# Two products of one activation, done as seven block products and fifteen sums

## What was changed

PE, the order of its stages (cut; `three_passes` is as before):

```diff
-            stage_g(0)
+            stage_p("P1")
             stage_l(1)
-            stage_c(1)
-            stage_d(0, [{KT - 1: query}, {0: scores, KT - 1: spread}, {}, {}])
-            stage_d(1)
+            stage_c(1, C_ORDER[1])
+            stage_p("P2", after={2: query, 3: scores})
+            stage_p("P6", after={1: spread})
+            stage_p("P5")
+            stage_p("P3")
+            stage_p("P7")
+            stage_p("P4", closes=False)
             stage_u(0)
-            stage_g(1)
             stage_u(1)
...
+            def stage_p(product, closes=True, after={}):
+
+                pe.wait_ge(product_lo, weights_at[product])
                 for m in range(KT):
...
+                    free_bank(product, m)
+                    for k in range(CK):
+                        if m == 0:
+                            pe.wait_ge(acts_lo, acts_at[product, k])
+                        weights = parts(weights_of[product], slice(None), k, slice(m * P, (m + 1) * P))
+                        last = three_passes(bank[product_banks[product][m]][:, :], weights,
+                                            acts_tile(acts_of[product], k), k == 0, closes and k == CK - 1)
+                    last.then_inc(product_done, 1)
```

DVE, the sums and the order of its list (cut):

```diff
+                nc.vector.tensor_tensor(out, a, b, ALU.subtract).then_inc(t_summed, 1)
...
+                out, a, b, op = {1: (s1, a21, a22, ALU.add), 2: (s2, s1, a11, ALU.subtract),
+                                 3: (s3, a11, a21, ALU.subtract), 4: (s4, a12, s2, ALU.subtract)}[n]
+                nc.vector.tensor_tensor(out[:, :], a[:, :], b[:, :], op).then_inc(s_summed, 1)
...
+            def plus_bank(out, product, m, value, ready):
+
+                dve.wait_ge(product_done, products_to[product] + m + 1)
+                nc.vector.tensor_tensor(out, bank[product_banks[product][m]][:, :], value, ALU.add).then_inc(ready, 1)
...
+            low_weights("P1")
+            low_acts("P2", 1)
+            combine_weights(1)
+            add_x(1, 0)
+            combine_weights(2)
+            low_weights("P2")
             split_lora_a(1)
...
+            add_x(1, 1)
+            split_x1(1, 0)
+            combine_weights(3)
+            add_x(1, 2)
+            split_x1(1, 1)
+            combine_weights(4)
+            add_x(1, 3)
+            split_x1(1, 2)
+            split_x1(1, 3)
+            for c in range(CHUNKS):
+                low_up(c)
+            low_weights("P6")
+            low_weights("P5")
+            split_ax(1)
+            low_weights("P7")
+            sum_of_c(1, 2)
+            low_weights("P4")
+            sum_of_c(1, 0)
+            subtract_tile("T1", 0)
+            subtract_tile("T2", 0)
```

More of the change, by code:

```diff
@@ L91, in adaln_ffn_program @@
     banks_of = {("F", 0): [5, 6, 7, 4], ("C", 0): [5, 6, 7, 5], ("F", 1): [6, 7, 5, 6],
-                ("C", 1): [7, 5, 6, 7], ("D", 0): [5, 6, 7, MISC], ("D", 1): [5, 6, 7, 5]}
-    group_no = {(*g, m): KT * n + m for n, g in enumerate(banks_of) for m in range(KT)}
+                ("C", 1): [7, 5, 6, 7]}
+    C_ORDER = [[0, 1, 2, 3], [2, 0, 3, 1]]
+    group_no = {(kind, h, m): KT * n + (C_ORDER[h].index(m) if kind == "C" else m)
+                for n, (kind, h) in enumerate(banks_of) for m in range(KT)}
     group_bank = sum(banks_of.values(), [])
+    GROUPS = len(group_bank)
     def bank_user_before(g):
@@ L99, in bank_user_before @@
         return users[-1] + 1 if users else 0
-    BASE_BANKS = [0, 1, 2, 4]
-    whole_tiles = [(m, BASE_BANKS[m], 0, HB) for m in range(KT)]
-    out_tiles = [whole_tiles, whole_tiles[:-1] + [(KT - 1, BASE_BANKS[-1], 0, HB // 2), (KT - 1, MISC, HB // 2, HB)]]
+    LOWER, UPPER = [0, 1, 2, 4], [5, 6, 7, MISC]
+    PRODUCTS = ["P1", "P2", "P6", "P5", "P3", "P7", "P4"]
+    product_banks = {"P1": LOWER, "P2": LOWER, "P6": UPPER, "P5": LOWER, "P3": UPPER, "P7": LOWER, "P4": UPPER}
+    products_to = {p: KT * n for n, p in enumerate(PRODUCTS)}
+    WEIGHTS = ["P1", "P2", "P6", "P5", "P7", "P4", "P3"]
+    weights_at = {p: n + 1 for n, p in enumerate(WEIGHTS)}
+    ACTS = [("P1", 0), ("P1", 1), ("P2", 0), ("P2", 1), ("P6", 0), ("P5", 0), ("P6", 1), ("P5", 1),
+            ("P7", 0), ("P7", 1), ("P3", 0), ("P3", 1), ("P4", 0), ("P4", 1)]
+    acts_at = {key: n + 1 for n, key in enumerate(ACTS)}
+    T_SUMS = [("T1", 0), ("T2", 0), ("T1", 1), ("T2", 1), ("T3", 0), ("T3", 1), ("T4", 0), ("T4", 1)]
+    summed_at = {key: n + 1 for n, key in enumerate(T_SUMS)}
+    t_of = {"P5": "T1", "P6": "T2", "P7": "T3", "P4": "T4"}
+    raw_at = {(h, m): KT * h + C_ORDER[h].index(m) + 1 for h in range(HALVES) for m in range(KT)}
+    out_tiles = [[(m, UPPER[m], 0, HB) for m in range(KT)],
+                 [(m, LOWER[m], 0, HB) for m in range(KT - 1)]
+                 + [(KT - 1, LOWER[-1], 0, HB // 2), (KT - 1, UPPER[0], HB // 2, HB)]]
     tiles_before = [0, KT]
@@ L128, in adaln_ffn_program @@
         ident = sb("ident", [P, P])
-        zeros = sb("zeros", [P, TOK])
+        zeros = y_tok[0]
         c_sum = sb("c_sum", [P, KT, B])
@@ L143, in adaln_ffn_program @@
         coeffs = sb("coeffs", [P, KT, B])
-        x_pair = [pair(f"x{i}", [P, KT, S]) for i in range(2)]
+        x_parts = sb("x_parts", [P, 2, 2, KT * S], F32R)
+        x_pair = [tuple(x_parts[:, i, part, :].rearrange("p (k s) -> p k s", k=KT) for part in range(2)) for i in range(2)]
         wd_pair = pair("wd", [P, KT, FEAT])
@@ L157, in adaln_ffn_program, with f32, half_of, by_k @@
         c_pair = pair("c", [P, KT, TOK])
-        c_of, h_of = [c_pair, y_pair], [x1_pair, c_pair]
+        c_raw = [sb(f"c_raw{h}", [P, KT, TOK]) for h in range(HALVES)]
+        h_of = [y_pair, c_pair]
+        def f32(ap):
+            return ap.bitcast(F32)
+        def half_of(two, c):
+            return tuple(part[:, c * CK:(c + 1) * CK, :] for part in two)
+        def by_k(ap):
+            return ap.rearrange("p (k n) -> p k n", k=CK)
+        up0, up1 = (staged[chunk_no["up", 0, c] % STAGES] for c in range(CHUNKS))
+        a21, a22 = (staged[chunk_no["worg", 0, c] % STAGES] for c in range(CHUNKS))
+        a11, a12 = (staged[chunk_no["down", 0, c] % STAGES] for c in range(CHUNKS))
+        s1, s2 = (staged[chunk_no["w0", B - 1, c] % STAGES] for c in range(CHUNKS))
+        s3, s4 = a11, a12
+        raw_weights = {"P1": a11, "P2": a12, "P6": s2, "P5": s1, "P7": s3, "P4": a22, "P3": s4}
+        weights_of = {"P1": half_of(down_pair, 0), "P2": half_of(down_pair, 1), "P6": half_of(worg_pair, 0),
+                      "P5": half_of(worg_pair, 1), "P7": half_of(down_pair, 0),
+                      "P4": (x_parts[:, 0, :, :], x_parts[:, 1, :, :]),
+                      "P3": half_of(w1_pair, 0)}
+        acts_of = {"P1": half_of(c_pair, 0), "P2": half_of(c_pair, 1), "P6": half_of(y_pair, 0),
+                   "P5": half_of(y_pair, 1), "P7": half_of(x1_pair, 0), "P3": half_of(c_pair, 0),
+                   "P4": half_of(x1_pair, 1)}
+        b11, b21, b12, b22 = (half for raw in c_raw for half in (raw[:, 0:CK, :], raw[:, CK:KT, :]))
+        t1, t3, t4 = b11, b12, b21
+        act_tiles = {"P1": [b11[:, k, :] for k in range(CK)], "P2": [b21[:, k, :] for k in range(CK)],
+                     "P3": [b22[:, k, :] for k in range(CK)], "P5": [t1[:, k, :] for k in range(CK)],
+                     "P6": [y_tok[k][:, :] for k in range(CK)], "P7": [t3[:, k, :] for k in range(CK)],
+                     "P4": [t4[:, k, :] for k in range(CK)]}
+        def in_slots(a, b):
+            return [(a, b)[m // 2][:, m % 2 * TOK:(m % 2 + 1) * TOK] for m in range(KT)]
+        p1_sb = in_slots(up0, up1)
+        v_sb, d0_sb, w_sb = p1_sb, in_slots(s1, s2), in_slots(a22, a12)
+        d1_sb = [c_raw[1][:, m, :] for m in range(KT)]
+        total = [v_sb, w_sb]
         lora_a_parts = sb("lora_a_parts", [P, HB // 2, KT, 4, R], F32R)
@@ L192, in adaln_ffn_program @@
         f_hi, f_lo = sem("f_hi"), sem("f_lo")
-        c_hi, c_lo, h_hi = sem("c_hi"), sem("c_lo"), sem("h_hi")
+        c_raw_ready = sem("c_raw_ready")
+        t_summed, acts_hi, acts_lo = sem("t_summed"), sem("acts_hi"), sem("acts_lo")
+        s_summed, product_hi, product_lo = sem("s_summed"), sem("product_hi"), sem("product_lo")
+        up_hi, up_lo = sem("up_hi"), sem("up_lo")
+        product_done = sem("product_done")
+        p1_copied = sem("p1_copied")
+        d0_ready, v_ready, w_ready, d1_ready = sem("d0_ready"), sem("v_ready"), sem("w_ready"), sem("d1_ready")
+        x1_added, p7_added = [sem(f"x1_added{h}") for h in range(HALVES)], [sem(f"p7_added{h}") for h in range(HALVES)]
+        h_hi, h_lo = sem("h_hi"), sem("h_lo")
         lora_a_rounded, lora_a_split = sem("lora_a_rounded"), sem("lora_a_split")
@@ L394, in split_ax, with raw_c @@
                 last.then_inc(ax_rounded, 1)
-            def split_c(h, m):
+            def raw_c(h, m):
                 g = group_no["C", h, m]
-                if m == 0:
+                if raw_at[h, m] == 1:
```

(282 more changed lines are left out.)

32 lines of the change are left out of this document (14 added, 18 removed).

## What the kernel has to compute

```python
x1 = x + ((x @ w0[id].T) @ wd.T + bias0)               # stages A and F
c  = x1 @ w1.T + bias1 + 0.5 * (x1 @ lora_a[label]) @ lora_b.T   # stages L and C
coeffs = softmax((mean_s(c) @ wq.T) @ keys.T / sqrt(128))        # 8 experts of rank 64
base = c @ worg.T                                      # stage G
h = coeffs * (c @ down)                                # stage D, all experts side by side
out = x1 + base + h @ up                               # stage U
```

## Where the time went without the edit

| | before |
|---|---|
| median of 3 runs | 157.65 us (157.4 to 157.77) |
| the profiled execution, its own time | 158.77 us |
| its span in the profile | 157.1 us |
| PE busy | 151.0 us (96%), 788 matmuls |
| DVE busy | 77.3 us (49%), 137 instructions |
| ACT busy | 56.9 us (36%), 108 instructions |
| granted TensorE clock | 1.0 of full speed in all 40 slices |

### One profiled run, no edit

One profiled execution on the slowest core, in us unless ns is written; L12 is line 12 of the kernel. 1 busy time (PEld: TensorE's weight loads), 2 busy tenths in 40 slices (PEclk: granted clock), 3 DMA queues, 4 the chain that ended last, 5 costly groups with the idle time before them and its releaser, 6 DMA issues.

```text
span 157.1 us, 2111 instructions
## 1 busy us (share of the span) xinstructions
PE 151.0 (96%) x788; PEld 126.2 (80%) x788; DVE 77.3 (49%) x137; ACT 56.9 (36%) x108; POOL 8.6 (5%) x24
## 2 busy tenths in 40 slices
PE   5899999999799999999999999999999999999992
PEld 2299998799588887888889788778888888889892
DVE  1001999699896972966940354428343423000321
ACT  2001397795679524533901513035443100000000
POOL 2000001135132000000000000000000000000000
PEclk9999999999999999999999999999999999999999
DMA  3899999999948000000000000000000042200224
GB/s 70 264 358 421 406 403 403 403 397 392 333 154 279 10 4 0 0 0 0 0 0 4 0 0 0 0 0 4 0 0 0 0 131 69 67 4 0 67 67 134
DMA packets 10074, 19.03 MB, mean 121 GB/s; under 512 B 1360, under 2 KB 5456, under 8 KB 10064
## 3 DMA queue, kind: packets, MB, share of 16 engines
q1 hardware_dynamic: 8992, 17.57, 30.9%
q0 software_dynamic: 496, 1.05, 1.9%
q10 hardware_dynamic: 576, 0.27, 0.8%
HBM read 16.79 MB, written 2.10 MB: 120 GB/s over the span
## 4 chain that ended last, share of the span: by engine, by line
PE 73%; DMA 10%; POOLq 6%; issue 5%; SPq 4%; ACT 1%; DVE 0%; ACTq 0%
PE bank L696 22%; PE bank L698 22%; PE bank L697 22%; POOLq L294 6%; DMA staged<-w 6%; DMA lora_a_sb<-lora_a 4%; PE bank L805 2%; SPq L252 2%; PE bank L728 1%; PE bank L819 1%; SPq L257 1%; PE bank L744 1%; PE bank L858 1%; SPq L247 0%; ACT y_tok L345 0%
## 5 line engine op out<-in xcount | busy, mean ns | idle before, releaser
L615 DVE TENSOR_TENSOR x<-bank,x 128x512 f32<-128x512 f32 (+1 forms) x9 | 5.7, 633 | 25.4 <-PE bank L698 25.4
L696 PE MATMUL bank<-y_hi,wd_hi 128*128 128x256 f32 (+1 forms) x48 | 15.6, 325 | 0.0
L697 PE MATMUL bank<-y_lo,wd_hi 128*128 128x256 f32 (+1 forms) x48 | 15.3, 318 | 0.0
L698 PE MATMUL bank<-y_hi,wd_lo 128*128 128x256 f32 (+1 forms) x48 | 15.3, 318 | 0.0
L486 DVE TENSOR_TENSOR y_lo<-bank,y_hi 128x512 fp32r<-128x512 f32 x8 | 5.5, 688 | 17.1 <-ACT y_hi L355 17.1
L728 PEld LDWEIGHTS bank<-x,staged 128*128 128x128 f32 x96 | 10.9, 192 | 2.6 <-issue 2.6
L696 PE MATMUL bank<-x1s_hi,w_hi 128*128 128x512 f32 x32 | 12.6, 393 | 0.0
L697 PE MATMUL bank<-x1s_lo,w_hi 128*128 128x512 f32 x32 | 12.5, 391 | 0.0
L698 PE MATMUL bank<-x1s_hi,w_lo 128*128 128x512 f32 x32 | 12.5, 390 | 0.0
L728 PE MATMUL bank<-x,staged 128*128 128x128 f32 x96 | 11.4, 277 | 0.7 <-DMA staged<-w 0.7
L696 PEld LDWEIGHTS bank<-y_hi,wd_hi 128*128 128x128 f32 x48 | 9.1, 190 | 1.3 <-DVE y_lo L486 0.7
(11 more groups left out here) (116 smaller groups left out, 346.9 us busy)
## 6 DMA issues: line engine op xcount, KB each, us to landing
staged<-w SPq DMA_DIRECT2D x18, 512.0 KB, 8.8
x<-xT SPq DMA_DIRECT2D x7, 256.0 KB, 7.2
out<-x SPq DMA_DIRECT2D x7, 256.0 KB, 2.6
staged<-wd SPq DMA_DIRECT2D x2, 512.0 KB, 9.6
staged<-worg SPq DMA_DIRECT2D x2, 512.0 KB, 9.3
staged<-down SPq DMA_DIRECT2D x2, 512.0 KB, 9.2
staged<-up SPq DMA_DIRECT2D x2, 512.0 KB, 4.6
lora_a_sb<-lora_a POOLq DMA_DIRECT2D x8, 64.0 KB, 5.1
```

The lines of the kernel that those rows point to most:

```text
L615: nc.vector.tensor_tensor(x1_tile, by_batch(bank[at][:, :])[:, b0:b1, :], x1_tile, ALU.add)\
L696: nc.tensor.matmul(acc, s_hi, m_hi, start=first, stop=False)
L697: nc.tensor.matmul(acc, s_hi, m_lo, start=False, stop=False)
L698: return nc.tensor.matmul(acc, s_lo, m_hi, start=False, stop=last)
```

## On the chip

Run time went down by 3.2%.

The kernel after takes 152.9 us (median of 4 runs, 152.1 to 156.84) against 157.71 us before (157.4 to 157.78). The ratio is 0.9682, with a 95% interval of 0.9629 to 0.9734. The run of 156.84 us is a disturbed one and is not in the ratio; the median of the other three is 152.46 us. The profiled executions took 152.46 us (span 150.6 us) and 158.77 us (span 157.1 us).

A forecast was written before the change was run, and what follows sets the result against it. The prediction took PE to bound the kernel where the change acts: 157.65 - 5.4 (fewer matmuls) + 0.6 (wait in C(1)) = 152.8 us, less some 0.1 us for G(1)'s halved last tile. It predicted 152.7 us, range 151.9 to 154.4 us.

The forecast's parts named there:

- The saving of 5.4 us: G and D of both halves: 168 matmuls in place of 192, 0.23 us apart, save about 5.4 us.
- the cut last tile of G(1): End of G(1): its halved last tile also goes, saving some 0.1 us.
- the sums stay off the path: Work added to DVE and ACT counts only where PE must wait, expected in one place, C(1).
- The low parts of T2: Ahead of product P6: DVE has them ready about 2.7 us before, so PE does not wait.
- V, W and D(1): Later products: DVE ends these sums one to three us before the banks are wanted.
- the wait of 0.6 us in C(1): In C(1): split of ax ends near 83.3 us, PE wants it near 82.75 us; about 0.6 us wait.
- the last x1 split: DVE's list before C(1): from 62.6 us, this split ends near 77.5 us, just in time.
- The stretch behind that list: DVE before C(1): four low parts, 4.6 us together, then the split of ax, 0.84 us, ending near 83.3 us.
- The way to the other side: At six changes of product: sums in PSUM hold PE 1 us each, giving 158.5 us; slower by over 0.2% 0.06.

## Review

### Why the prediction was right, and where one step missed

The main cause of the measured time is the count of matmuls. Seven block products in place of eight take 24 matmuls of 512 columns from an engine that does not wait for the rest of the kernel to any extent that matters. With one product multiplied twice, and everything else as in the kernel after, the kernel took 157.67 us, the time of before (ratio 0.9998), and its stretch from F(1) to the last matmul was 92.50 us against 92.60 before and 87.07 after.

**The saving of 5.4 us held.** Matmuls of 512 columns start 0.227 us apart in both kernels, at the full granted clock: a product of 24 takes 5.44 us. D, both halves of G and their small products took 10.88 + 23.83 + 11.04 = 45.75 us before, and the seven products with the same small ones 5.44 + 34.69 = 40.13 us, 5.62 us less. Of that, 5.44 us are the 24 matmuls, and the remaining 0.18 us is nearly all the cut last tile of G(1), which had been put at some 0.1 us. The Trainium skill ("TensorE: Matmul & The Clock Gate", Back-to-back issue gap) gives for 512 columns 512/2.4 + 2.5 ns, about 216 ns, as the gap of an isolated matmul, and about 131 ns for a sustained stream of weight loads and matmuls; 24 matmuls would by that be an estimated 5.2 or 3.1 us. The trace differs from both, with 227 ns in such a stream, and decides for 5.44 us.

**That the sums stay off the path held.** DVE's work in this stretch went from 37.10 to 71.62 us. With nearly all of the sums cut away DVE lost 24 us and PE's stretch only 0.11 us. The low parts of T2, put at 2.7 us ahead of P6, were there at 94.9 us, and P6 started at 97.65 us. V, W and D(1) had been put at one to three us ahead. V's first tile came about 2 us ahead of P3; W's and D(1)'s first tiles came 4 to 6 us ahead of P7 and P4, earlier than reckoned, so this miss cost nothing.

**The term that was mis-sized is the wait of 0.6 us in C(1).** The place was right: it is the one point where DVE has no slack, ahead of the first lora product, which needs the split of ax. A further sum just there, which put the split 1.13 us later, made the stretch 1.12 us longer; the same sum amid the products made no difference (87.08 us). But C(1) is only 0.11 us longer than before, not 0.6. DVE ended the split at 81.79 us, with F(1) starting at 60.76; the prediction had it at 83.3 us with F(1) at 61.69, so it came about 0.6 us earlier than reckoned. This is the timeline of DVE in the kernel after, in the list ahead of it:

```profile
61.68 0.69 DVE L706 TENSOR_REDUCE c_sum<-bank 128x4 f32<-128x512 f32 x1 [1.00 <-ACT c_raw L474]
...
69.11 0.74 DVE L674 SCALAR_TENSOR_TENSOR x<-bank,bias_sb,x 128x512 f32<-128x512 f32 x1
69.77 0.68 DVE L628 TENSOR_TENSOR x1s_lo<-x,x1s_hi 128x512 fp32r<-128x512 f32 x1
70.37 1.22 DVE L746 TENSOR_TENSOR staged<-staged 128x1024 f32<-128x1024 f32 x1
71.51 0.74 DVE L674 SCALAR_TENSOR_TENSOR x<-bank,bias_sb,x 128x512 f32<-128x512 f32 x1
72.17 0.68 DVE L628 TENSOR_TENSOR x1s_lo<-x,x1s_hi 128x512 fp32r<-128x512 f32 x1
...
74.56 1.47 DVE L628 TENSOR_TENSOR x1s_lo<-x,x1s_hi 128x512 fp32r<-128x512 f32 x2
76.29 2.36 DVE L628 TENSOR_TENSOR wd_lo<-staged,wd_hi 128x1024 fp32r<-128x1024 f32 x2 [0.26 <-ACT wd_hi L509]
78.57 2.35 DVE L628 TENSOR_TENSOR worg_lo<-staged,worg_hi 128x1024 fp32r<-128x1024 f32 x2
80.95 0.84 DVE L628 TENSOR_TENSOR ax_parts<-bank,ax_parts 32x256 fp32r<-32x256 f32 x2
```

The row of 0.68 us is followed by the next after 0.60 us, that of 0.74 after 0.66, that of 1.22 after 1.14. The prediction's 14.9 us for the list up to the last x1 split (62.6 to 77.5 us) are what six instructions of 1.2 us and eleven of 0.7 us add up to, so it summed durations where steps from start to start count. The list took 14.35 us (61.68 to 76.03 us), which is the half microsecond that this split came early. The Trainium skill ("Perfetto Trace Analysis", DVE / Act Engine Instruction) says that the profiler's end of such an instruction is when the memory has acknowledged its writes, and that the next may begin to fetch before; the trace agrees, with 0.08 us of overlap per row.

The stretch behind that list came out as put: from the last x1 split to the end of the split of ax it took 5.76 us, where the prediction has 5.8 us. But its terms there do not give its figure: 77.5 + 4.6 + 0.84 is 82.94 us and not 83.3, and 0.36 us stands in no term. The trace has 0.26 us of it as a wait of DVE for ACT, ahead of the low parts of up. By the named terms alone the wait in C(1) would have been put at 0.2 us.

The hand-over from DVE to PE was not counted either. PE starts the lora product at 81.90 us, 0.11 us behind the end of DVE's row, and 0.10 us behind it in the run with the further sum. A step of 0.23 us behind the matmul at 81.61 would be 81.84 us. By these times the split was there 0.05 us before PE's turn, and what is left of the wait is this hand-over.

The wait is also easily overlooked. PE's records overlap (0.39 us long, 0.227 us apart), so C(1) shows PE busy for 11.98 of 11.98 us, and the list of PE's waits has no line for it. The start times show it, in the timeline of PE in the kernel after:

```profile
81.61 0.39 PE L980 MATMUL bank<-x1s_hi,w_lo 128*128 128x512 f32 x1
81.90 0.47 PE L1099 MATMUL bank<-ax_parts,lora_b_parts 128*128 128x512 f32 x1
82.20 0.39 PE L978 MATMUL bank<-x1s_hi,w_hi 128*128 128x512 f32 x1
```

From 81.61 to 81.90 and on to 82.20 us is 0.59 us, where two undisturbed steps are 0.45 and the same two took 0.49 us in the kernel before (87.98 to 88.47 us).

**The way to the other side did not happen.** The prediction feared that late sums in PSUM would hold PE for 1 us at each of the six changes of product, which it put at 158.5 us (152.7 + 6 is 158.7). That would have shown as the 34.69 us of the six products growing to about 40.7; they took 34.69 us with the sums, with the sums cut, and with one sum more.

**The total.** 5.62 us less in the products, 0.11 us more in C(1) and hundredths elsewhere make the 5.53 us of the stretch; 157.71 - 5.53 is 152.2 us. The median of 152.9 us lies above that, half way between two runs at 152.46 and 153.33 us (the others took 152.1 and 156.84 us), while the interval of the ratio, 4.2 to 5.9 us of gain, holds it. That the median came within 0.2 us of the predicted 152.7 us is thus partly luck: the too large wait and the high median lean the same way. What made the run at 153.33 us longer can't be said, as it has no trace.

### What to carry to other kernels

Where one engine bounds the kernel as PE does here, at full clock and with hardly a wait, look first at the count of its instructions: an algebraic saving there paid in full because the other engines handed over in time, and 34.5 us of new DVE work cost 0.11 us. To find what it will cost, lay the strict list of the helping engine beside the times at which the bound engine wants each piece, by start-to-start steps and not by durations, add the hand-over (0.1 us here), and look for the one point with no slack; the share of busy time (74% here) says nothing of it. Compare two profiles by the stretch that the change touches, not by their spans: here a late load in one execution added 0.9 us that wasn't the change's.

### What the runs showed of the hardware that was not expected

The stores of the output now come from tiles whose 512 columns lie together, where x1 had four pieces of 128 columns far apart. The DMA lines of the page before:

```profile
DMA packets 10074, 19.03 MB, mean 121 GB/s; under 512 B 1360, under 2 KB 5456, under 8 KB 10064
...
out<-x SPq DMA_DIRECT2D x7, 256.0 KB, 2.6
```

and of the page after:

```profile
DMA packets 7131, 19.03 MB, mean 126 GB/s; under 512 B 1360, under 2 KB 1616, under 8 KB 7120
...
out<-staged SPq DMA_DIRECT2D x7, 256.0 KB, 2.0
```

The same bytes went in 2,943 packets fewer, and a store of 256 KB lands 0.6 us sooner in the median. The end of the kernel hardly shows it (2.81 and 2.77 us behind the last matmul): the last store, the one that the end waits for, is half as large as these. That the fewer packets make the store land sooner is likely but not tested by itself: the two kernels also differ in when their stores start.
